# Moving products, scalings and growth levels inside the slot of a gated slot-attention kernel

## The diff under test

The four chunk-end products leave `mix_products` of level 0 and become `mix_ends`, with a semaphore of their own (`ends_ready`), issued before the products of level 1. The mix products of level 6 are issued behind the first two output products of u4 in round 5. DVE's first scaling of V comes before the last tap of u1's first convolution. Growth level 1 comes before the first tap of the third convolution in round 6, and level 3 moves from the start of the next slot to the end of this one. The last column of chunk 1 is computed by the product of round 0 (257 columns instead of 256), so that round 1 has one column less there and round 2 one product and one scaled column less. The first hunk, which only adds the name of the semaphore, is cut.

```diff
...
@@ -301,6 +301,7 @@
 
         def grow_W_ends(pool, u3):
 
+            pool.wait_ge(ends_ready, u3.count(1, 1))
             ends = W[:, :].rearrange("p (c t) -> p c t", t=P)[:, :, P - 1]
             nc.gpsimd.tensor_tensor(ends, ends, tot[:, u3.par, T - 8:T - 4], ALU.mult).then_inc(W_step, 1)
 
@@ -440,7 +441,7 @@
                 nc.vector.tensor_scalar(tile(c), tile(c), mv[:, c, 0:1], rs[:, c:c + 1], ALU.subtract, ALU.mult)\
                     .then_inc(ffn["done"], 1)
 
-        GROWN_EARLY = 3
+        GROWN_EARLY = 4
 
         def grow_U(dve, u, lev):
 
@@ -482,6 +483,7 @@
         def silu_w(dve, u):
 
             dve.wait_ge(tanh_done, u.count(4, 1))
+            wait(dve, ends_ready, u.count(1, 1 - 2))
             wait(dve, mix_ps_ready, u.count(7, 1 - 14))
             for e in range(2):
                 dst = wT[:, u.par % 2, e * T // 2:(e + 1) * T // 2].rearrange("p (q t) -> p q t", q=2)
@@ -566,9 +568,8 @@
                 nc.vector.tensor_scalar(v, v, chunk_tot(u2.par, 2), None, ALU.mult).then_inc(V_step, 1)
                 return
             if r == 2:
-                v = V_ps[:, :].rearrange("p (n t) -> p n t", n=2)[:, :, 2 * P - 1]
-                tots = tot[:, u2.par, T - 8:T - 4].rearrange("p (n e) -> p n e", e=2)[:, :, 1]
-                nc.vector.tensor_tensor(v, v, tots, ALU.mult).then_inc(V_step, 1)
+                v = V_ps[:, T - 1:T]
+                nc.vector.tensor_scalar(v, v, chunk_tot(u2.par, 3), None, ALU.mult).then_inc(V_step, 1)
             v = after_odd(V_ps[:, :], lev)
             nc.vector.tensor_tensor(v, v, block_tot(u2.par, lev, 0), ALU.mult).then_inc(V_step, 1)
 
@@ -592,6 +593,7 @@
             wait(dve, mix_done, u3.count(7, lev))
             dve.wait_ge(mix_ps_ready, u3.count(7, lev + 1))
             if lev == 0:
+                dve.wait_ge(ends_ready, u3.count(1, 1))
                 nc.vector.tensor_copy(A2[:, :, P - 1], mix_ps[:, 0, T // 2:T // 2 + C]).then_inc(far_done, 1)
 
         def mix(dve, lev):
@@ -641,17 +643,17 @@
             if r == 0:
                 pe.wait_ge(UT_done, u2.count(6, 1))
                 pe.wait_ge(A_done, u2.count(4, 3))
+                cols = slice(T // 2 - 1, T)
                 for c in range(2):
-                    last = add(slice(T // 2, T), UT_top[:, c, :], A[:, c, T // 2:T], start=(c == 0))
+                    last = add(cols, UT_top[:, c, :], A[:, c, cols], start=(c == 0))
             elif r == 1:
                 pe.wait_ge(UT_done, u2.count(6, 2))
                 for c in (0, 2):
-                    cols = slice(c * P + P - 1, (c + 2) * P)
+                    cols = slice(c * P + P - 1, (c + 2) * P - (1 if c == 0 else 0))
                     last = add(cols, UT_top[:, 2 + c // 2, :], A[:, c, cols])
             else:
                 if r == 2:
                     pe.wait_ge(A_done, u2.count(4, 4))
-                    add(slice(2 * P - 1, 2 * P), UT_top[:, 1, :], A[:, 1, 2 * P - 1:2 * P])
                     add(slice(T - 1, T), UT_top[:, 4, :], A[:, 3, T - 1:T])
                 i = 2 + (r - 2) // 2
                 pe.wait_ge(UT_done, u2.count(6, i + 1))
@@ -678,9 +680,6 @@
             if lev == 0:
                 pe.wait_ge(aT_done, u3.count(1, 1))
                 wait(pe, mix_done, u3.count(7, 0))
-                for c in range(C):
-                    nc.tensor.matmul(mix_ps[:, 0, T // 2 + c:T // 2 + c + 1], chunk_of(U_chunks(u3), c),
-                                     W[:, (c + 1) * P - 1:(c + 1) * P], start=True, stop=True)
             else:
                 if lev == 1:
                     wait(pe, mix_done, u3.count(7, -1))
@@ -694,6 +693,13 @@
                 last = nc.tensor.matmul(mix_ps[:, half, p * P:(p + 1) * P], Ulev(u3, lev)[:, p * P:(p + 1) * P],
                                         after_odd(W[:, p * T // 2:(p + 1) * T // 2], lev), start=True, stop=True)
             last.then_inc(mix_ps_ready, 1)
+
+        def mix_ends(pe, u3):
+
+            for c in range(C):
+                last = nc.tensor.matmul(mix_ps[:, 0, T // 2 + c:T // 2 + c + 1], chunk_of(U_chunks(u3), c),
+                                        W[:, (c + 1) * P - 1:(c + 1) * P], start=True, stop=True)
+            last.then_inc(ends_ready, 1)
 
         def outputs(pe, u3):
 
@@ -1068,10 +1074,15 @@
                 if u1:
                     conv_tap(dve, u1, 0, 0)
                     conv_tap(dve, u1, 0, 1)
+                if u2:
+                    descend(dve, u2, 1)
+                if u1:
                     conv_tap(dve, u1, 0, 2)
                 for r in range(1, LEVELS):
-                    if u2:
+                    if u2 and r > 1:
                         descend(dve, u2, r)
+                    if u1 and r == 6:
+                        grow_U(dve, u1, 1)
                     if u3 and r < 8:
                         mixable(dve, u3, r - 1)
                     if u2 and r == 1 and u3:
@@ -1097,8 +1108,8 @@
                         wait(dve, y_ps_ready, u4.count(2, 0))
                         nc.vector.scalar_tensor_tensor(tg[:, :], tg[:, :], 1.0, work_ps[:, 1, :], ALU.add, ALU.mult)\
                             .then_inc(og_done, 1)
-                    if u1 and r in (5, 6):
-                        grow_U(dve, u1, r - 5)
+                    if u1 and r == 5:
+                        grow_U(dve, u1, 0)
                     if u1 and r == 8:
                         conv_tap(dve, u1, 2, 2)
                     if u2 and r == 8:
@@ -1106,6 +1117,7 @@
                         states(dve, u2, 1)
                     if u1 and r == 8:
                         grow_U(dve, u1, 2)
+                        grow_U(dve, u1, 3)
 
 
             dve.wait_ge(acc_done, 4 * B * H)
@@ -1225,6 +1237,7 @@
                     key_query(pe, u2, 2)
                     turn_U(pe, u2, 0)
                 if u3:
+                    mix_ends(pe, u3)
                     mix_products(pe, u3, 1)
                 if u2:
                     pe.wait_ge(A_done, u2.count(4, 3))
@@ -1256,7 +1269,7 @@
                         pe.wait_ge(low_done, 3 * u1.h + 2)
                         pe.wait_ge(fexp_done, u1.count(1, 1))
                         project(u1, 2)
-                    if u3 and 0 < r < IN_CHUNK - 1:
+                    if u3 and 0 < r < IN_CHUNK - 2:
                         mix_products(pe, u3, r + 1)
                     if u2 and r == 0:
                         turn_U(pe, u2, 2)
@@ -1279,6 +1292,8 @@
                             last = mm(work_ps[:, r - 5, c * HID:(c + 1) * HID], tg[:, t0:t0 + P], wo[:, :],
                                       start=True, stop=True)
                         last.then_inc(y_ps_ready, 1)
+                    if u3 and r == IN_CHUNK - 2:
+                        mix_products(pe, u3, r + 1)
                     if u2 and r == 7:
                         chunk_states(pe, u2)
                     if u3 and r == 7:
```

More of the change, by code:

```diff
@@ L195, in build @@
                  "proj_ps_ready gate_ps_ready wT_ps_ready vT_ps_ready A_ps_ready UT_ps_ready V_ps_ready KV_ps_ready s_ps_ready "
-                 "aT_ps_ready mix_ps_ready o_ps_ready onT_ps_ready y_ps_ready "
+                 "aT_ps_ready mix_ps_ready ends_ready o_ps_ready onT_ps_ready y_ps_ready "
                  "conv_step silu_done qk_done gate_set decay_step U_step V_step max_step mix_done Sv_step vN_done og_done ys_done acc_done "
@@ L204, in build @@
          proj_ps_ready, gate_ps_ready, wT_ps_ready, vT_ps_ready, A_ps_ready, UT_ps_ready, V_ps_ready, KV_ps_ready, s_ps_ready,
-         aT_ps_ready, mix_ps_ready, o_ps_ready, onT_ps_ready, y_ps_ready,
+         aT_ps_ready, mix_ps_ready, ends_ready, o_ps_ready, onT_ps_ready, y_ps_ready,
          conv_step, silu_done, qk_done, gate_set, decay_step, U_step, V_step, max_step, mix_done, Sv_step, vN_done, og_done, ys_done, acc_done,
```

## The computation

```python
def step(carry, xs):
    Sk, Sv = carry
    q_t, k_t, v_t, w_t, g_t, b_t = xs
    gt = jnp.exp(g_t)
    bw = b_t[:, :, None] * w_t
    Sk = Sk * gt[:, :, None, :] + k_t[..., :, None] * bw[:, :, None, :]
    Sv = Sv * gt[..., None] + bw[..., None] * v_t[:, :, None, :]
    s = jnp.einsum('bhd,bhdm->bhm', q_t, Sk) * SCALE
    a = jax.nn.softmax(s, axis=-1)
    o_t = jnp.einsum('bhm,bhmd->bhd', a, Sv)
    return ((Sk, Sv), o_t)
...
q = short_conv(h @ Wq, cq)
k = short_conv(h @ Wk, ck)
v = short_conv(h @ Wv, cv)
w = l2norm(rs(short_conv(h @ Ww, cv), M))
g = rs(jax.nn.log_sigmoid(h @ Wf1 @ Wf2), M)
beta = jax.nn.sigmoid(h @ Wb)
...
o = o * jax.lax.rsqrt(jnp.mean(o * o, axis=-1, keepdims=True) + EPS)
o = o * norm_w * jax.nn.sigmoid(gate)
return o.reshape(o.shape[0], o.shape[1], -1) @ Wo
```

## The kernel as it stood

| what | value |
|---|---|
| time, median of 3 runs (lowest to highest) | 2210.34 us (2206.46 to 2210.6) |
| profiled execution: its time; its span | 2209.84 us; 2208.1 us |
| TensorE busy (PE) | 1995.0 us, 90% |
| TensorE weight loads (PEld, beside PE) | 1623.4 us, 74% |
| VectorE busy (DVE) | 1758.9 us, 80% |
| GpSimd busy (POOL) | 1434.8 us, 65% |
| ScalarE busy (ACT) | 1392.1 us, 63% |
| chain that ended last, by engine | PE 55%, DVE 20%, issue 14%, POOL 7%, ACT 3% |
| mean granted TensorE clock | 0.973 |

### Its profile

One profiled execution on the slowest core, in us unless ns is written; L12 is line 12 of the kernel. 1 busy time (PEld: TensorE's weight loads), 2 busy tenths in 40 slices (PEclk: granted clock), 3 DMA queues, 4 the chain that ended last, 5 costly groups with the idle time before them and its releaser, 6 DMA issues.

```text
span 2208.1 us, 41858 instructions
## 1 busy us (share of the span) xinstructions
PE 1995.0 (90%) x12192; PEld 1623.4 (74%) x12192; DVE 1758.9 (80%) x4091; ACT 1392.1 (63%) x3935; POOL 1434.8 (65%) x2461
## 2 busy tenths in 40 slices
PE   7799999999999999999999999999999999997576
PEld 6577777777777777777777777777777777775465
DVE  1788888888888888888888888888888888883555
ACT  2466766767666666667676666666676766663322
POOL 4367676777676776767776767767677767675233
PEclk8799999999999999999999999999999999998698
DMA  2000000000000000000000000000000000000000
GB/s 64 6 2 1 16 1 14 3 14 3 14 3 14 3 1 16 1 15 3 15 2 14 3 14 3 1 16 1 14 2 14 3 14 3 5 1 1 17 19 19
DMA packets 41736, 20.69 MB, mean 9 GB/s; under 512 B 13744, under 2 KB 41520, under 8 KB 41520
## 3 DMA queue, kind: packets, MB, share of 16 engines
q1 hardware_dynamic: 41520, 18.10, 3.0%
HBM read 15.99 MB, written 2.10 MB: 8 GB/s over the span
## 4 chain that ended last, share of the span: by engine, by line
PE 55%; DVE 20%; issue 14%; POOL 7%; ACT 3%; DMA 1%; DVEq 0%; POOLq 0%; SPq 0%; ACTq 0%
PE proj_ps L607 12%; PE V_ps L662 9%; PE mix_ps L694 8%; DVE conv L478 7%; PE work_ps L721 6%; DVE wT L471 4%; DVE U L460 4%; PE tr_ps L631 3%; PE work_ps L707 3%; POOL acc L554 3%; PE proj_ps L1268 3%; PE proj_ps L1297 2%; PE V_ps L640 2%; ACT conv L333 2%; PE tr_ps L671 2%
## 5 line engine op out<-in xcount | busy, mean ns | idle before, releaser
L478 DVE SCALAR_TENSOR_TENSOR conv<-proj_ps,coefs,conv 128x511 f32<-128x511 f32 (+2 forms) x768 | 563.3, 734 | 69.7 <-ACT conv L333 59.7
L694 PE MATMUL mix_ps<-W,U 128*128 128x128 f32 x1792 | 308.8, 294 | 56.8 <-POOL W L300 44.7
L300 POOL TENSOR_TENSOR W<-W,tot 128x256 f32<-128x256 f32 x384 | 256.2, 667 | 152.8 <-PE mix_ps L694 152.8
L822 POOL TENSOR_TENSOR A_lev<-A,masks 128x256 f32<-128x256 f32 x448 | 333.1, 744 | 10.6 <-ACT A L376 10.6
L694 PEld LDWEIGHTS mix_ps<-W,U 128*128 128x128 f32 x1792 | 245.1, 191 | 113.8 <-issue 100.3
L662 PE MATMUL V_ps<-A_lev,UT 128*128 128x128 f32 x1792 | 285.1, 282 | 34.0 <-DVE V_ps L573 33.9
L662 PEld LDWEIGHTS V_ps<-A_lev,UT 128*128 128x128 f32 x1792 | 241.3, 191 | 62.7 <-DVE V_ps L573 59.3
L600 DVE COPY_PREDICATED A<-masks,mix_ps 128x256 f32<-128x256 uint32 x448 | 268.3, 599 | 9.7 <-PE mix_ps L694 9.7
L471 DVE TENSOR_TENSOR wT<-wT,tot 128x128 f32<-128x128 f32 x768 | 219.5, 326 | 41.8 <-DVE U L460 1.8
L607 PE MATMUL proj_ps<-hT_hi,w_hi 128*128 128x512 f32 x512 | 224.1, 438 | 9.8 <-DVE conv L478 8.7
L300 POOL TENSOR_TENSOR W<-W,gT 128x256 f32<-128x256 f32 x64 | 54.0, 844 | 274.3 <-PE mix_ps L694 274.3
(11 more groups left out here) (175 smaller groups left out, 4893.0 us busy)
## 6 DMA issues: line engine op xcount, KB each, us to landing
acc<-in_L_attn_hidden_states SPq DMA_DIRECT2D x1, 2048.0 KB, 8.4
w_raw<-in_L_attn_Ww SPq DMA_DIRECT2D x16, 128.0 KB, 2.3
w_raw<-in_L_attn_Wq SPq DMA_DIRECT2D x16, 128.0 KB, 2.3
w_raw<-in_L_attn_Wk SPq DMA_DIRECT2D x16, 128.0 KB, 2.5
w_raw<-in_L_attn_Wv SPq DMA_DIRECT2D x16, 128.0 KB, 2.5
wo_raw<-in_L_attn_Wo SPq DMA_DIRECT2D x16, 128.0 KB, 2.1
out_x<-acc SPq DMA_DIRECT2D x4, 512.0 KB, 2.9
wf_head<-in_L_attn_Wf SPq DMA_DIRECT2D x16, 64.0 KB, 1.9
```

Source lines behind the costliest of these rows:

```text
L300: nc.gpsimd.tensor_tensor(w, w, block_tot(u3.par, lev, 0), ALU.mult).then_inc(W_step, 1)
L478: nc.vector.scalar_tensor_tensor(y_, proj_ps[:, CONV_BANK[i], 0:T - back], filt(u, i, KW - 1 - back), y_, ALU.mult, ALU.add).then_inc(conv ...
L694: last = nc.tensor.matmul(mix_ps[:, half, p * P:(p + 1) * P], Ulev(u3, lev)[:, p * P:(p + 1) * P], after_odd(W[:, p * T // 2:(p + 1) * T / ...
L822: nc.gpsimd.tensor_tensor(dst, diag_after_odd(lev), mask_cols(lev), ALU.mult)\
```

## Timing with the edit

New time over old: 0.9669, so faster.

The changed kernel takes 2137.36 us (median of 4 runs, 2134.18 to 2139.72) against 2210.47 us for the kernel before: 73.1 us less, a ratio of 0.9669 with a 95% interval of 0.9656 to 0.9682. The forecast was 2118 us.

What follows compares the result with a forecast made beforehand. TensorE was taken to bound the slots; 114 us of its waits plus 11 us for the end column made at most 125 us, of which about three quarters, 92 us, would stay: 2118 us, range 2085 to 2165 us.

Steps and rivals of the forecast that it cites:

- TensorE bounds the slots, and what it stops waiting for is gained: In 64 full slots: TensorE, busy 1995.0 of 2208.1 us, can give back three repeated waits, together 114.3 us.
- The chunk-end products behind the level-0 mix products, so that GpSimd starts earlier: At level 0: GpSimd's chain starts about 0.8 us earlier, aimed at TensorE's 44.7 us of waits for W's growth.
- The scaling of V ahead of the tap, to take away 35.7 us of waits: On DVE: overtaking a convolution tap brings V's first scaling forward by more than the 0.6 us TensorE waits for it.
- The sum: TensorE's waits for W's growth (44.7 us), V's first scaling (35.7) and later scalings (33.9) add to 114.3 us.
- Growth level 1 in the 0.88 us in which DVE waits for ScalarE, and the later scalings of V earlier: On DVE: growth level 1 fills its 0.88 us wait for ScalarE's tap, aimed at 33.9 us of later-scaling waits.
- Level 3 does not quite fit before the maximum: At the slot's end: growth level 3, estimated at 1.4 us, slightly overfills DVE's 0.89 us idle before the maximum.
- The story of a slower kernel: Level 3 delays maximum and exponentials, mix level 6 the outputs: over 2 us a slot back, 2225 us; slower chance 0.05.
- The end column, estimated at 11 us: Joining the end column to the upper product removes one of two products, 0.17 us a slot or 11 us.
- At most 125 us, of which three quarters stay: Whole kernel: 114 us of waits plus 11 us bound the gain; DVE's little idle time leaves about 92 us.

## Looking back

### Why the forecast was right in direction and too large by 19 us

The main cause of the 73.1 us: TensorE, which bounds the slots, waits less in rounds 5 to 7, which give about half of it (0.60 of 1.24 us in the slot read, 38 us in 64 slots), because two moves work together there. The last mix level now stands behind output products that need nothing from GpSimd, and DVE runs growth level 1 in the time in which it waits for ScalarE's part of a convolution. The rest came from the chunk-end products (24.4 us when put back alone) and the end column (13.5 us); one move of the six, the scaling of V ahead of a convolution tap, cost 32.5 us. With level 1 alone put back the kernel took 2191.33 us, 54.0 us more; with the mix level alone put back, 2155.19 us, 17.8 us more. The distance on TensorE from the transposes of round 5 to the product of round 7 shows how they join (3.97 us is the kernel before, in which the other moves are not made either):

| | last mix level in its old place | last mix level moved |
|---|---|---|
| growth level 1 in its old place | 3.97 us | 4.34 us |
| growth level 1 moved | 3.79 us | 3.37 us |

Point by point:

- **TensorE bounds the slots, and what it stops waiting for is gained: right.** Its idle time fell by 38.0 us and its busy time by 34.0 us, together the 72 us by which the span became shorter.
- **The chunk-end products behind the level-0 mix products, so that GpSimd starts earlier: right.** TensorE's waits for GpSimd's W (the softmax weights that it grows) fell from 44.7 to 6.0 us. About 17 of these 39 us belong to the later mix level, since the waits were 23.3 us with that alone put back. With the four products alone put back in front they were 72.7 us and the kernel took 2161.71 us, 24.4 us more.
- **The scaling of V ahead of the tap, to take away 35.7 us of waits: wrong, and this is the step that made the forecast too large.** The waits for this scaling, at TensorE's second upper product, went, but TensorE then stood 41.4 us for the first mixing copy (DVE's copy of finished mix products), which DVE runs behind both the scaling and the tap in either order. The sum counted the end of one wait and did not ask which of DVE's next results TensorE needs. It also aimed two moves at that one wait: the growth level that left the front of the slot had already made DVE early. DVE stood idle 0.72 us ahead of the scaling, the length of the tap, 49.6 us in the whole run, and only 2.6 us with the level alone put back. With the tap alone put back in front TensorE waited 0.9 us for the scaling, and the kernel took 2104.90 us, 32.5 us less than with the change whole. The move cost about what it was to bring; without it the gain would have been 105 us.
- **Growth level 1 in the 0.88 us in which DVE waits for ScalarE, and the later scalings of V earlier: right in mechanism, mis-sized by the list of waits.** The list showed 33.9 us before and still 25.9 us after, 8 us of gain; undone alone, the move was worth 54.0 us. The old wait of 0.47 us a slot was only what was left of DVE's chain behind TensorE's other delays. When the later mix level takes those away, the chain stands there in full: 1.33 us with level 1 alone put back. That is the old 0.47 us, 0.49 us by which the later mix level brings TensorE forward, and 0.37 us because the growth copy took 0.78 instead of 0.41 us beside GpSimd's work.
- **Level 3 does not quite fit before the maximum: right, and small.** In most slots it fits: DVE's maximum starts 0.03 to 0.08 us after the product that it needs. In every fourth slot it starts about 1 us after it; there a growth copy takes 1.41 us beside GpSimd's split of new weights (at 741.03 us, for example). TensorE's waits for the exponentials rose from 3.0 to 11.8 us. With level 3 alone put back they were 3.0 us again, but TensorE waited 6.7 us for the end of the growth at the front, and the kernel took 2147.72 us, 10.4 us more, so the move pays on balance. The story of a slower kernel, in which maximum and outputs give back over 2 us a slot, did not happen.
- **The end column, estimated at 11 us: right in mechanism, 13.5 us when undone alone.**
- **At most 125 us, of which three quarters stay: a bound that was too simple.** Undone one at a time, five parts cost 120 us in sum (54.0, 24.4, 17.8, 13.5, 10.4) and the sixth gives 32.5 us: 88 us net, against 73.1 us measured. The parts do not add up, as the table of rounds 5 to 7 shows. The three quarters were an allowance with no row that sizes it, so that the forecast came within 19 us is in part luck.

Idle time in the profile was also less than what a wait cost. The last mix level showed 0.26 us of idle time before the change; from the transposes ahead of it to the second pair of output products it was 2.47 us before and 1.98 us after, 0.49 us. The products behind the wait are recorded with 0.68 us and those in the stream with 0.61 us. This may be part of how busy time falls by 34.0 us when the end column accounts for only about 14 us. The Trainium skill (Perfetto Trace Analysis, "Tensor Engine Instruction (MATMUL, LD_WEIGHTS)") says that the profiler estimates the ends of TensorE's instructions and does not observe them. No run here shows how an end is found; 0.26 us by the idle column against 0.49 us by starts makes starts the safer thing to subtract.

### What to carry to other kernels

When a wait of the bounding engine is taken away by reordering another engine, follow that engine's order to the next result which the bounding engine needs: swapping two instructions does nothing for a result that stands behind both. Where two engines are late at the same place, the list of waits names the later one only; its time is neither what a move is worth nor a bound for two moves together, so compare the distances between starts and undo each move alone. After a change that makes an engine early, the old order of the neighbours can be the better one again.

### What the runs showed of the hardware

VectorE's growth copy, 128x256 f32 from SBUF to SBUF, took 0.29 us when GpSimd did nothing (row of 1016.55 us of the kernel before), and 0.41, 0.78 and 0.80 us beside GpSimd's mask product. In all three of these cases it ended 0.16 us after that product: at 1008.21 against 1008.05 in the kernel before, 1029.82 against 1029.66 in the changed one, and 1003.35 against 1003.19 with growth level 1 put back. In the whole trace of the kernel before, all 62 growth copies that started during a mask product ended 0.14 to 0.16 us after it. Rows of the kernel before:

```profile
1007.31 0.74 POOL L822 TENSOR_TENSOR A_lev<-A,masks 128x256 f32<-128x256 f32 x1
...
1016.55 0.29 DVE L460 COPY U<-wT 128x256 f32<-128x256 f32 x1
```

And in the changed kernel:

```profile
1028.92 0.74 POOL L828 TENSOR_TENSOR A_lev<-A,masks 128x256 f32<-128x256 f32 x1
```

The Trainium skill (SBUF — State Buffer, "Who interferes with whom") says that a copy in a two-port mode and a GpSimd instruction exclude each other for a whole instruction, and that the one which comes later blocks fully. The trace agrees for a copy that comes second: it ended the same 0.16 us behind the product, with 0.25, 0.62 or 0.64 us of the product left when it started. The mode of the copy is not in the rows. VectorE's growth copies took 189.3 us before and 223.4 us after the change for the same 448 instructions: in an order that fits TensorE better, more of their time passes beside GpSimd's work. In round 6 the copy of 0.80 us ends the tap behind it later, and this may be what the remaining 25.9 us of waits for the scalings of V are made of; it was not tried.
